# Single 128-column transposes and float32 products placed between 512-column products in a fused attention and FFN kernel

### What does this kernel compute?

```python
def attn(x, Wv, Wk, bk, Wq, bq, Wo):           # T_BLK = 128, DECAY = 0.99, 4 blocks to a sequence
    v = x @ Wv * (1.0 - DECAY)
    k = sigmoid(x @ Wk + bk);  q = sigmoid(x @ Wq + bq)
    ...                                          # q, k, v in blocks of 128 tokens
    a = einsum('bntd,bnsd->bnts', q, k) * decays
    y = einsum('bnts,bnsv->bntv', a, v)
    kv_blk = einsum('bntd,bntv->bndv', k, v * decays[T_BLK - 1, :, None])
    kv2 = concatenate([zeros, kv_blk[:, :-1]], axis=1)
    kv = einsum('nm,bmdv->bndv', block_decays, kv2)
    y2 = einsum('bntd,bndv->bntv', q, kv) * decays[:, :1]
    return (y + y2).reshape(B, T, Dv) @ Wo

def ffn(x, w_gate, w_up, w_down):                # hidden width 384; int weights scaled by 1/127
    return (silu(x @ wg.T) * (x @ wu.T)) @ wd.T

xn = layernorm(x)
out = x + attn(xn, ...) + ffn(xn, ...)
```

### Which lines change?

Key transposes go between the wide products of gate and up of chunk 1, and the next sequence's row transposes between those of chunk 2, one after each wide product. Down's chunk 0 moves from behind the attended rows to between the keys-times-rows products, and the attended rows and the first state products go between the wide products of the next queries and keys. The last sequence keeps attended rows and state products in a row. The arithmetic is the same.

```diff
--- before.py
+++ after.py
@@ -480,10 +480,10 @@
             def part(n):
                 return slice(n * P, (n + 1) * P)
 
-            def transpose_xn(b):
+            def transpose_first():
                 for n in range(NB):
-                    pe.wait_ge(xn_ready[b], n + 1)
-                    mm = nc.tensor.transpose(ps_t[:, part(n)], xn[b % 2][:, n], identity[:])
+                    pe.wait_ge(xn_ready[0], n + 1)
+                    mm = nc.tensor.transpose(ps_t[:, part(n)], xn[0][:, n], identity[:])
                 mm.then_inc(xT_psum_ready, 1)
 
             def query_keys_by_high(b):
@@ -495,18 +495,6 @@
             def query_keys_by_low(b):
                 pe.wait_ge(xT_lo_ready, b + 1)
                 nc.tensor.matmul(ps_q[:], qk_hi[:, 0], xT_lo[b % 2][:], start=False, stop=True).then_inc(q_psum_ready, 1)
...
-            def queries(b):
-            def keys(b):
...
@@ -517,22 +505,48 @@
                         nc.tensor.matmul(bank[:, cols], ffn_lo[:, m, chunk], moving_hi, start=False, stop=False)
                     return nc.tensor.matmul(bank[:, cols], ffn_hi[:, m, chunk], moving_hi, start=False, stop=stop)
 
+                def key_transpose(b, n):
+                    mm = nc.tensor.transpose(ps_t[:, part(n)], kT[b % 2][:, part(n)], identity[:])
+                    if n == LB - 1:
+                        mm.then_inc(k_tok_psum_ready, 1)
+
+                def row_transpose(b, n):
+                    pe.wait_ge(xn_ready[b], n + 1)
+                    mm = nc.tensor.transpose(ps_t[:, part(n)], xn[b % 2][:, n], identity[:])
+                    if n == NB - 1:
+                        mm.then_inc(xT_psum_ready, 1)
+
+                def beside(b, c, i):
+
+                    if c == 1 and i < LB:
+                        if i == 0:
+                            pe.wait_ge(k_ready, b + 1)
+                        key_transpose(b, i)
+                    elif c == 2 and b < B - 1:
+                        if i == 0:
+                            pe.wait_ge(k_tok_ready, b + 1)
+                        row_transpose(b + 1, i)
+
                 def gate_up(b, c):
                     x_hi, x_lo = xT_hi[b % 2][:], xT_lo[b % 2][:]
+                    chunk = part(c)
                     if c == 1:
                         pe.wait_ge(q_sig_ready, b + 1)
-                    weight_product(gate_bank[c], 0, c, x_hi, x_lo).then_inc(gate_psum_ready, 1)
-                    if c == 1:
-                        pe.wait_ge(k_ready, b + 1)
-                    weight_product(up_bank[c], 1, c, x_hi, x_lo).then_inc(up_psum_ready, 1)
+                    for m, bank, ready in ((0, gate_bank[c], gate_psum_ready), (1, up_bank[c], up_psum_ready)):
+                        nc.tensor.matmul(bank[:], ffn_hi[:, m, chunk], x_lo, start=True, stop=False)
+                        beside(b, c, 2 * m)
+                        if with_lo:
+                            nc.tensor.matmul(bank[:], ffn_lo[:, m, chunk], x_hi, start=False, stop=False)
+                        nc.tensor.matmul(bank[:], ffn_hi[:, m, chunk], x_hi, start=False, stop=True).then_inc(ready, 1)
+                        beside(b, c, 2 * m + 1)
 
                 def out_parts(b):
                     return [(ps_o, slice(0, T))] if b < B - 1 else list(zip(out_bank, OUT_PARTS))
 
-                def down(b, c, parts, start=False):
+                def down(b, c, parts):
                     pe.wait_ge(h_lo_ready[c], b + 1)
                     for bank, cols in parts:
-                        weight_product(bank, 2, c, h_hi[:, c, cols], h_lo[:, c, cols], cols, start=start, stop=False)
+                        weight_product(bank, 2, c, h_hi[:, c, cols], h_lo[:, c, cols], cols, start=False, stop=False)
 
                 def project(b, parts):
                     if b == B - 1:
@@ -553,6 +567,20 @@
                 pe.wait_ge(wvo_lo_ready, 1)
                 for b in range(B):
                     p, last = b % 2, b == B - 1
+
+                    def key_values(n):
+                        return nc.tensor.matmul(ps_a[:, part(n)], k_tok[:, n], xn[p][:, n], start=True, stop=True)
+
+                    def attended(n):
+                        nc.tensor.matmul(ps_z[:, part(n)], xn[p][:, n], att[:, n], start=(n == 0), stop=False)
+
+                    def recalled(n):
+                        if n == 0:
+                            pe.wait_ge(first_state_ready, b + 1)
+                        else:
+                            pe.wait_ge(state_ready, b * (LB - 1) + n)
+                        return nc.tensor.matmul(ps_z[:, part(n + 1)], state[:, n], qT[p][:, part(n + 1)], start=False, stop=(n == LB - 1))
+
                     if b > 0:
                         pe.wait_ge(h_ready, b * NH)
                     gate_up(b, 0)
@@ -560,9 +588,6 @@
                         down(b - 1, 2, out_parts(b - 1))
                         project(b - 1, out_parts(b - 1))
                     gate_up(b, 1)
-                    for n in range(LB):
-                        mm = nc.tensor.transpose(ps_t[:, part(n)], kT[p][:, part(n)], identity[:])
-                    mm.then_inc(k_tok_psum_ready, 1)
                     pe.wait_ge(q_ready, b + 1)
                     for n in range(NB):
                         mm = nc.tensor.matmul(ps_a[:, part(n)], kT[p][:, part(n)], qT[p][:, part(n)], start=True, stop=True)
@@ -570,29 +595,44 @@
                     pe.wait_ge(h_ready, b * NH + 1)
                     gate_up(b, 2)
                     pe.wait_ge(k_tok_ready, b + 1)
-                    if not last:
-                        transpose_xn(b + 1)
                     pe.wait_ge(att_ready, b + 1)
-                    for n in range(LB):
-                        mm = nc.tensor.matmul(ps_a[:, part(n)], k_tok[:, n], xn[p][:, n], start=True, stop=True)
-                    mm.then_inc(kv_psum_ready, 1)
-                    for n in range(NB):
-                        nc.tensor.matmul(ps_z[:, part(n)], xn[p][:, n], att[:, n], start=(n == 0), stop=False)
+                    key_values(0)
                     if b > 0:
                         pe.wait_ge(y_ready, b)
                     if last:
                         pe.wait_ge(h_ready, b * NH + 2)
-                    down(b, 0, out_parts(b), start=True)
-                    if not last:
+                    pe.wait_ge(h_lo_ready[0], b + 1)
+                    for bank, cols in out_parts(b):
+                        nc.tensor.matmul(bank[:, cols], ffn_hi[:, 2, part(0)], h_lo[:, 0, cols], start=True, stop=False)
+                    key_values(1)
+                    for bank, cols in out_parts(b):
+                        if with_lo:
+                            nc.tensor.matmul(bank[:, cols], ffn_lo[:, 2, part(0)], h_hi[:, 0, cols], start=False, stop=False)
+                        nc.tensor.matmul(bank[:, cols], ffn_hi[:, 2, part(0)], h_hi[:, 0, cols], start=False, stop=False)
+                    key_values(2).then_inc(kv_psum_ready, 1)
+                    attended(0)
+                    if last:
+                        for n in range(1, NB):
+                            attended(n)
+                        for n in range(LB):
+                            mm = recalled(n)
+                    else:
+                        x_hi, x_lo = xT_hi[1 - p][:], xT_lo[1 - p][:]
                         pe.wait_ge(h_ready, b * NH + 2)
-                        queries(b + 1)
-                        keys(b + 1)
-                    for n in range(LB):
-                        if n == 0:
-                            pe.wait_ge(first_state_ready, b + 1)
-                        else:
-                            pe.wait_ge(state_ready, b * (LB - 1) + n)
-                        mm = nc.tensor.matmul(ps_z[:, part(n + 1)], state[:, n], qT[p][:, part(n + 1)], start=False, stop=(n == LB - 1))
+                        pe.wait_ge(xT_hi_ready, b + 2)
+                        nc.tensor.matmul(ps_q[:], qk_hi[:, 0], x_hi, start=True, stop=False)
+                        attended(1)
+                        nc.tensor.matmul(ps_q[:], qk_lo[:, 0], x_hi, start=False, stop=False)
+                        attended(2)
+                        pe.wait_ge(xT_lo_ready, b + 2)
+                        nc.tensor.matmul(ps_q[:], qk_hi[:, 0], x_lo, start=False, stop=True).then_inc(q_psum_ready, 1)
+                        attended(3)
+                        nc.tensor.matmul(ps_k[:], qk_hi[:, 1], x_hi, start=True, stop=False)
+                        nc.tensor.matmul(ps_k[:], qk_lo[:, 1], x_hi, start=False, stop=False)
+                        recalled(0)
+                        nc.tensor.matmul(ps_k[:], qk_hi[:, 1], x_lo, start=False, stop=True).then_inc(k_psum_ready, 1)
+                        recalled(1)
+                        mm = recalled(2)
                     mm.then_inc(z_psum_ready, 1)
                     down(b, 1, out_parts(b))
                 for part_of_out in out_parts(B - 1):
```

(7 more changed lines are left out.)

### What does the profiler show before the change?

How to read it: one execution, slowest core, us unless ns; L and a number is a source line. 1 busy time by engine, 2 the same in 40 slices (tenths; PEclk the granted TensorE clock), 3 DMA queues, 4 the chain that set the end, 5 groups by cost and what they waited for, 6 DMA issues and landing times.

```text
span 94.2 us, 1565 instructions
## 1 busy us (share of the span) xinstructions
PE 87.9 (93%) x527; PEld 75.7 (80%) x527; DVE 70.1 (74%) x173; ACT 58.6 (62%) x107; POOL 65.1 (69%) x93
## 2 busy tenths in 40 slices
PE   3958799999999999999999999999999999999980
PEld 3936588888998789888988899878988898888950
DVE  0678899949895889768994989588976895398830
ACT  2467987673768386846767376838684676737420
POOL 3044999899659965997589965996599758705500
PEclk9999999999999999999999999999999999999998
DMA  2975450000720036001800082004200150002003
GB/s 66 308 267 128 130 188 0 7 0 0 259 78 0 0 135 203 7 0 61 277 0 0 0 243 91 7 0 132 90 0 0 58 164 3 7 0 111 0 7 111
DMA packets 4617, 7.39 MB, mean 78 GB/s; under 512 B 512, under 2 KB 1792, under 8 KB 4608
## 3 DMA queue, kind: packets, MB, share of 16 engines
q1 hardware_dynamic: 3888, 6.69, 21.9%
q10 hardware_dynamic: 720, 0.59, 1.9%
HBM read 5.18 MB, written 2.10 MB: 77 GB/s over the span
## 4 chain that ended last, share of the span: by engine, by line
PE 85%; DVE 4%; DMA 4%; issue 1%; SPq 1%; DVEq 0%
PE ps_z L580 8%; PE ps_a L568 8%; PE ps_a L577 6%; PE ps_o L515 6%; PE ps_o L518 6%; PE ps_z L595 6%; DMA ffn_int<-in_ffn_w 4%; PE ps_g L515 4%; PE ps_u L518 4%; PE ps_g L518 4%; PE ps_u L515 4%; PE ps_t L486 3%; PE ps_t L564 3%; PE ps_k L518 2%; PE ps_k L515 2%; PE ps_q L515 2%
## 5 line engine op out<-in xcount | busy, mean ns | idle before, releaser
L241 POOL TENSOR_TENSOR h_lo<-h,h_hi 128x512 fp32r<-128x512 f32 x23 | 29.6, 1288 | 16.2 <-ACT h_hi L295 16.2
L295 ACT CAST h_hi<-h 128x512 fp32r<-128x512 f32 x24 | 14.8, 617 | 5.5 <-DVE h L395 5.5
L236 POOL TENSOR_SCALAR xn<-xt,minus_mean,rstd 128x128 f32<-128x128 f32 x28 | 12.2, 453 | 1.2 <-issue 1.0
L291 ACT ACTIVATE sig_g<-ps_g 128x512 f32<-128x512 f32 x16 | 9.6, 600 | 4.8 <-PE ps_g L518 4.8
L389 DVE SCALAR_TENSOR_TENSOR silu_g<-ps_g,sig_g 128x512 f32<-128x512 f32 x16 | 11.0, 687 | 2.0 <-ACT sig_g L291 2.0
L291 ACT ACTIVATE sig_g<-ps_q 128x512 f32<-128x512 f32 x8 | 4.8, 598 | 10.8 <-PE ps_q L518 10.8
L413 DVE TENSOR_TENSOR z_lo<-ps_z,z_hi 128x512 fp32r<-128x512 f32 x7 | 4.8, 691 | 8.9 <-ACT z_hi L309 8.9
L395 DVE SCALAR_TENSOR_TENSOR h<-ps_u,silu_g 128x512 f32<-128x512 f32 x16 | 11.0, 686 | 0.3
L515 PE MATMUL ps_o<-h_lo,ffn_hi 128*128 128x512 f32 (+1 forms) x24 | 10.7, 447 | 0.0
L518 PE MATMUL ps_o<-h_hi,ffn_hi 128*128 128x512 f32 (+1 forms) x24 | 9.3, 388 | 0.0
L366 DVE BATCH_NORM_STATS2 stats<-xt 128x6 f32<-128x128 f32 x32 | 6.9, 277 | 3.1 <-DMA xt<-in_x_tok 3.1
(11 more groups left out here) (107 smaller groups left out, 212.8 us busy)
## 6 DMA issues: line engine op xcount, KB each, us to landing
xf<-in_x_feat SPq DMA_DIRECT2D x8, 256.0 KB, 2.9
xt<-in_x_tok SPq DMA_DIRECT2D x7, 256.0 KB, 2.7
out_y<-y_out SPq DMA_DIRECT2D x7, 256.0 KB, 2.0
ffn_int<-in_ffn_w SPq DMA_DIRECT2D x3, 192.0 KB, 4.1
out_y<-y_out SPq DMA_DIRECT2D x1, 192.0 KB, 1.9
qk_f<-in_qk_w ACTq DMA_DIRECT2D x1, 129.0 KB, 3.2
decay_c<-in_decay ACTq DMA_DIRECT2D x1, 128.5 KB, 4.3
xt<-in_x_tok SPq DMA_DIRECT2D x1, 128.0 KB, 2.4
```

The lines of the kernel that those rows point to most:

```text
L236: nc.gpsimd.tensor_scalar(xn[p][:, n], xt[b][:, n], minus_mean[p][:, n:n + 1], rstd[p][:, n:n + 1], ALU.add, ALU.mult).then_inc(xn_ready[b ...
L241: nc.gpsimd.tensor_tensor(h_lo[:, c], h[:, c], h_hi[:, c].bitcast(F32), ALU.subtract).then_inc(h_lo_ready[c], 1)
L291: nc.scalar.activation(sig_g[:, c], gate_bank[c][:], ACT.Sigmoid, scale=SCALE).then_inc(sig_g_ready, 1)
L295: nc.scalar.copy(h_hi[:, c], h[:, c]).then_inc(h_hi_ready, 1)
```

### What were the times without the change?

| | before |
|---|---|
| median of 3 runs | 96.72 us (96.71 to 97.57) |
| profiled execution, its own time | 95.98 us |
| its span in the profile | 94.2 us |
| granted TensorE clock, mean | 0.996 |
| TensorE products (PE) busy | 87.9 us (93%) |
| TensorE weight loads (PEld) busy | 75.7 us (80%) |
| VectorE (DVE) / ScalarE (ACT) / GpSimd (POOL) busy | 70.1 / 58.6 / 65.1 us |
| share of the chain that ended last held by PE | 85% |

### What did the forecast say?

TensorE was taken to bound the loop, with gain 0 from interleaving. Waits of 0.9 us in seven sequences and about 0.55 us in the last made 1.4 us, shaded to 1.2 us: 97.9 us, range 96.6 to 98.8 us.

### Did it help?

Slower: a run takes 2.5% more time than it did.

| | before | after |
|---|---|---|
| median | 96.72 us | 98.72 us (98.61 to 99.11, 4 runs) |
| ratio, with its 95% interval | | 1.0246 (1.0195 to 1.0298) |
| profiled execution, its own time | 95.98 us | 98.68 us |
| its span | 94.2 us | 96.9 us |
| PE / PEld busy | 87.9 / 75.7 us | 90.7 / 77.0 us |

The account below looks back on a forecast made before the run.

Parts of the forecast that it names:

- Narrow products do not get cheaper between wide ones: TensorE's loop: a 128-column pass stays 0.11 us between wide products, gain 0; the opposite would give near 94.9 us.
- Where the wait stands: TensorE at down's chunk 0, wanted at 56.24, low part ready at 56.32: about 0.12 us in each of seven sequences.
- Some 0.05 us until TensorE goes on: Hand-over at down's chunk 0: TensorE resumes some 0.05 us after GpSimd ends the low part of h.
- The first sequence was counted like the middle ones, at 0.12 us: Down's chunk 0 in the first sequence: one of seven waits of about 0.12 us, 0.9 us in all.
- The last sequence: Down's chunk 0 there: no row transposes ahead (0.44 us), so a wait of about 0.55 us with no slack behind.
- Shading the sum from 1.4 to 1.2 us: Total of the waits in all sequences: 1.4 us, lowered to 1.2 us as each is a difference of near numbers.

### Why was the prediction right in direction and too small?

The prediction was 97.9 us, 1.2 us or 1.2% above the kernel before. The measured median is 98.72 us, and the ratio of 1.0246, some 2.4 us, is about twice the predicted loss.

**Main cause.** The change made TensorE ask for the low part of h, chunk 0, some 1.5 us earlier, about when GpSimd finished it or before. TensorE, which had no idle time in the loop, then stood still once per sequence: 0.18 us in each of the six middle ones and 0.47 us in the last. In the first, the profiled execution of the changed kernel lost 0.23 us, after a start that a fallen clock had made 0.76 us longer; in an execution with the clock up, a kernel with the same order on TensorE lost 0.95 us there. With that value the sum is 2.5 us. The cause is shown from several sides. With down's chunk 0 wanted 0.66 us later and the interleaving kept, the ratio to the kernel before was 1.0053 (1.0004 to 1.0101). With TensorE's program of the changed kernel untouched and only h rounded earlier on ScalarE from the second sequence on, it was 1.0092 (1.0056 to 1.0128), and a middle sequence took 10.19 us as against 10.38. With the early place alone and no other interleaving, it was 1.0408 (1.0251 to 1.0565).

**Narrow products do not get cheaper between wide ones: right.** The prediction read from load spacing that a pass of 128 columns costs 0.11 us wherever it stands, as the next wide product's load has only the narrow pass to hide behind. In the changed kernel transposes take 0.11 us and their neighbours 0.23 us, and a middle sequence with down's chunk 0 one key product later took 10.19 us, against 10.20 before. The Trainium skill, page "TensorE: Matmul & The Clock Gate", section "LDWEIGHTS (loading the stationary operand)", gives a load in ns as its columns divided by 1.2, from which 128 columns are estimated at 107 ns; the traces agree, with narrow passes' loads 0.11 us apart. The Trainium skill, same page, section "Back-to-back issue gap", gives about 81 ns for a sustained pair of load and 128-column product; here such pairs went 0.11 us apart in every kernel, and the measurement decides for this one.

**Where the wait stands: right in the middle sequences.** It named down's chunk 0 and the hand-over from ScalarE's rounding over GpSimd to TensorE, with a longer wait in the last sequence.

**"Some 0.05 us until TensorE goes on": a step that failed.** In a middle sequence the low part ended at 57.77, 0.02 us before it was wanted, while the prediction had it end 0.08 us after. That estimate was on the safe side. But the waiting product's load began 0.11 us after that end, and by the spacing of loads the product streamed 0.22 us after it. The two errors went against each other and left 0.18 to 0.20 us in place of 0.12: over six sequences 0.36 us too little or more.

**The first sequence was counted like the middle ones, at 0.12 us: the larger step that failed.** With the clock up it lost 0.93 us when down's early place was the only change, and 0.95 us with the whole interleaving. There GpSimd normalizes the next sequence's rows just before it makes the low part of h. The trace of the kernel before shows it, first the timelines of ScalarE and GpSimd and then the chain:

```profile
13.57 0.61 ACT L295 CAST h_hi<-h 128x512 fp32r<-128x512 f32 x1
...
14.97 1.28 POOL L241 TENSOR_TENSOR h_lo<-h,h_hi 128x512 fp32r<-128x512 f32 x1
```

```profile
15.39 0.67 PE ps_a L577 x6
```

ScalarE had rounded h by 14.18, but GpSimd began on the low part at 14.97 and ended it at 16.25. One key product behind the start of these is 15.39 + 0.22 = 15.61. That is a miss of 0.64 us, with the 0.22 us of the hand-over 0.86 us.

**The last sequence: right in size, 0.47 us against 0.55, with a wait overlooked.** Without row transposes ahead of it, the wait is longer, and the time goes straight to the end. The prediction named the low part alone; VectorE's h of chunk 1, which the code waits for at the same place there, ended only 0.09 us before it, and with h rounded earlier it was the wait that kept the last sequence 0.38 us above before.

**Shading the sum from 1.4 to 1.2 us was wrong.** Near differences had been taken as a reason to go lower. They could as well be larger, and here each hand-over that just missed cost 0.22 us.

### What carries over to other kernels?

When an engine has no idle time, moving a consumer forward is safe only by the slack that its operand has, counted from the producer's end plus the hand-over, and that slack has to be read in the first and the last turn of the loop too. Putting narrow products between wide ones bought no time on TensorE here; what it bought was an earlier end of the transposes, which matters only if another engine's chain hangs on them. In the first turn the producer's engine can be busy with other work: here that turn alone lost as much as five middle ones. When a wait does appear, advancing the producer is one way out, but look at the first and the last turn: the same advance that saved 0.18 us in the middle made the first row transpose of the first sequence wait 0.7 us, and in the last sequence another wait took its place.

### What did the runs show of the hardware?

A product that just misses its operand costs far more than the miss. With the low part ended 0.02 us ahead of need, TensorE lost 0.20 us: 0.11 us from GpSimd's end to the start of the product's weight load, 0.11 us more until it streamed. The list of waits did not show it.

TensorE's clock at the start was not the same in all executions, with the same code there. Busy time, granted clock (1.00 is 2.4 GHz, 0.50 is 1.2 GHz), DMA share and GB/s from 9 to 10 us, of before and then of after:

```profile
9.00:10.00 1.00, 1.00 (x5) 0.56 (x3) 0.97 (x6) 0.97 (x5) 0.78 (x2) 1.00 1.02 377
```

```profile
9.00:10.00 1.00, 1.00 (x4) 0.71 (x4) 0.97 (x5) 0.97 (x4) 0.77 (x2) 0.50 0.87 328
```

In both, TensorE had stood idle for 1.1 us before the first row transposes; in one of them the clock then fell. Wide products went 0.43 us apart instead of 0.23 until 11.69 us. In the kernel before, TensorE stood idle for 0.50 us just ahead of the first gate product, until VectorE had written `wvo_lo`, and in this execution of after it did not. So the slower products cost less than their sum: most of the 0.76 us by which the first gate product ended later. The mean clock alone does not tell such executions: the profile of the kernel with h rounded first has a granted clock of 1.00 from 11 to 12 us, and its products there go 0.43 us apart too.

```profile
11.00:12.00 1.00, 1.00 (x4) 0.77 (x3) 0.59 (x5) 0.22 (x1) 1.00 (x2) 1.00 0.39 150
```

```profile
11.04 0.63 PE L493 MATMUL ps_k<-xT_hi,qk_lo 128*128 128x512 f32 x1
...
11.46 0.63 PE L497 MATMUL ps_q<-xT_lo,qk_hi 128*128 128x512 f32 x1
```

What such a fall costs depends on the kernel. Among the executions that were measured beside the variants and count in their ratios, those of the kernel before took 96.3 us in the mean at a mean granted clock of 1.000 (14 of them) and 96.9 us below it (11). The changed kernel took 99.11 and 98.75 us at 1.000 and 98.68 and 98.61 us at 0.982. Four executions are few, and no run shows it by itself, but they fit the traces: in the changed kernel TensorE waits for GpSimd in the first sequence anyway, and the time that the fallen clock takes is time that it would have waited. So neither one span against another nor a first sequence by itself compares the two kernels; start and first sequence are taken together, with medians beside them.
